# Attention over eight batches: the order of the units at a change of batches

## The chip, the cores and the metric

The kernel runs on one core of one Trainium2 chip. The metric is the device time of one execution in microseconds, as the median of several; lower is better. The engines are TensorE (PE, with its weight loads PEld), VectorE (DVE), ScalarE (ACT), GpSimd (POOL) and SyncE (SP, which here only starts DMAs). Each runs its own instructions in the order of the program, and waits on semaphores that the others raise.

## The reference, cut to what matters

The whole program is two layers on 8 x 1024 tokens of width 256: linear attention, a mixture of experts, then softmax attention, then a second mixture of experts, with a norm behind each. The change lies in the softmax attention of the second layer and in the norms on both of its sides:

```python
x = _layernorm(x + _L0_ffn_ref(...))        # "norm_x2": the rows x2 that the attention reads
Q = X @ W_q + b_q; K = X @ W_k + b_k; V = X @ W_v + b_v
A = jax.nn.softmax(jnp.einsum('bsd,btd->bst', Q, K) * scale, axis=2)
x = _layernorm(x + jnp.einsum('bst,btv->bsv', A, V))   # "norm3": the rows x3
```

## The kernel before, in words

`stage_c` takes the eight batches of 1024 tokens one after the other, each as eight tiles of 128 rows. All products are made in three passes of split operands (a high part, and the rest as a low part), so every result in PSUM is first copied by ScalarE into its high part (L2013, L2048) and then subtracted by VectorE into its low part (L2128, L2130, L2196). A result is usable, and its PSUM bank free, only when VectorE's step is done.

Three lists of units are written out by hand, one each for TensorE, ScalarE and VectorE. The units of batch b are:

- `x2T` (b, half): eight transposes of the normed rows into columns (L2384), two banks; it waits for `norm_x2` of that half.
- `q` (b, 0 to 3): the queries; 0 and 1 are the first half of the tokens, 2 and 3 the second. Six matmuls each.
- `v` (b, 0 to 3): the values, two tiles each, two banks each.
- `score` (b, j): the scores of row tile j against all 1024 tokens, 12 matmuls over two banks of a ring of their own.
- `max`, `shift` (VectorE, L2201, L2206), then `exp` (ScalarE, L2053): the softmax of tile j.
- `turn` (b, j): eight transposes of its probabilities (L2446), two banks; it waits for `exp`.
- `mix` (b, j): 24 matmuls with the values; VectorE adds the result to the rows (L2220) and takes their statistics (L2222).
- `stats2` (VectorE, L2230): the statistics of one row tile of the next batch, whose rows GpSimd has combined; `ln2` (L149 and following): 16 short instructions that make the scales of the next batch's norm out of all eight; `norm_x2` (ScalarE, L2009): four activations on half of its rows.
- `weigh` (ScalarE, L2071) and `keep` (L2065): gates on the experts' results and on the rows of a batch to come.
- `logits`, `route_a`, `route_b`, `route_c` (VectorE): the routing of the batch before.

All results other than scores go through one ring of four PSUM banks, in TensorE's order; each `v` begins on an even bank. So a unit waits for VectorE to free the bank used four places earlier.

GpSimd has a fixed order too. For each batch b it adds a bias, starts the gathers of the experts' results for row tiles 0 and 1 of batch b + 1, then waits at

```python
beside(("q", b, 3) if b else ("v", 0, 1))
```

until TensorE has finished the last queries of batch b. Behind it stand the gathers of tiles 2 and 3, `scale_rows` (the scales of norm3), `mark_rows` (from batch 2 on), and eight times `add_results` with, for the first four, the gather of a further tile (L1854). `add_results` (L1862, L1864) finishes a row tile of batch b + 1, and `stats2` waits for it. In the steady part of a batch the three lists repeat score, turn, mix for one tile after the other; on VectorE the statistics of tiles 2 to 4 stand behind tile 2's mix and those of tiles 5 and 6 ahead of `max` 5.

Of the kernel before, what the change touches and what calls it, by code (L numbers as in the profile page):

```python
# [1324 lines left out]
def stage_c(nc, d, ident, weights, slots, gates, x_first, x_second, x_third, late, results_stored, wqk_raw, wqk_in):  # L1325
# [71 lines left out]
    def tensor_order():  # L1397
        units = [("x2T", 0, 0), ("q", 0, 0), ("q", 0, 1), ("x2T", 0, 1), ("q", 0, 2), ("q", 0, 3), ("score", 0, 0),
                 ("v", 0, 0), ("score", 0, 1), ("v", 0, 1), ("v", 0, 2), ("v", 0, 3), ("turn", 0, 0)]
        for b in range(BATCHES):  # L1400
            n = b + 1
            for j in range(TILES - 3):
                units += [("score", b, j + 2), ("turn", b, j + 1), ("mix", b, j)]
                if j == (1 if b == LAST else 2) and b > 1:
                    units.append(("pos", b - 2))
            if b < LAST:
                units += [("score", b, 7), ("turn", b, 6), ("x2T", n, 0), ("mix", b, 5), ("x2T", n, 1), ("q", n, 0), ("q", n, 1),
                          ("turn", b, 7), ("mix", b, 6), ("score", n, 0), ("q", n, 2), ("q", n, 3),
                          ("mix", b, 7), ("v", n, 0), ("score", n, 1), ("v", n, 1), ("v", n, 2), ("v", n, 3), ("turn", n, 0)]
            else:  # L1410
                units += [("score", b, 7), ("turn", b, 6), ("mix", b, 5), ("turn", b, 7), ("mix", b, 6), ("pos", b - 1), ("x3T", 0), ("mix", b, 7)]
        for u in range(UNITS):
            ups = [("up", u, k) for k in range(UPS)]
            units += ups[0:2] + ([("out", u - 1)] if u else []) + ups[2:4] + ([] if u else [("scoreT", 0)]) + [("latent", u)] + ups[4:UPS] + experts_of(u)
        return units + [("out", UNITS - 1)]


    def scalar_order():
        def beginning(n):
            last = n == LAST  # L1420
            return [("v", n, 0), ("exp", n, 0), ("v", n, 1), ("exp", n, 1), ("v", n, 2), ("v", n, 3), ("turn", n, 0)] + ([] if last else [("weigh", n + 1, 0)])

        units = [("norm_x2", 0, 0), ("x2T", 0, 0), ("gate_weights",), ("norm_x2", 0, 1), ("q", 0, 0), ("q", 0, 1), ("x2T", 0, 1), ("q", 0, 2), ("q", 0, 3)]
        units += [("keep", 1, 0), ("keep", 1, 1)] + beginning(0)
        for b in range(BATCHES):
            n, p = b + 1, b - 1
            keep = [("keep", n + 1, 0), ("keep", n + 1, 1)] if n < LAST else []
            weigh = [("weigh", n, t) for t in range(TILES)] if b < LAST else [None] * TILES
            norm3 = [[("norm3", p, h)] if b else [] for h in range(2)]
            units += [("turn", b, 1), ("exp", b, 2)] + weigh[1:3] + ([("odds", p)] if b else [])  # L1430
            units += [("turn", b, 2), ("exp", b, 3)] + weigh[3:5]
            units += [("turn", b, 3), ("exp", b, 4)] + weigh[5:8]
            units += [("turn", b, 4), ("exp", b, 5)] + norm3[0]
            if b < LAST:
                units += [("turn", b, 5), ("exp", b, 6), ("norm_x2", n, 0), ("turn", b, 6), ("exp", b, 7), ("norm_x2", n, 1), ("x2T", n, 0), ("x2T", n, 1), ("q", n, 0), ("q", n, 1)] + \
                         norm3[1] + [("turn", b, 7), ("q", n, 2), ("q", n, 3)] + keep + beginning(n)
            else:
                units += norm3[1] + [("turn", b, 5), ("exp", b, 6), ("turn", b, 6), ("exp", b, 7), ("norm3", EARLY_POST, 0), ("odds", EARLY_POST), ("turn", b, 7), ("x3T", 0)]
        for u in range(UNITS):
            for k in range(UPS + 1):  # L1440
                units += ([("relu", u, k)] if k < UPS else []) + ([("square", u, k - 1)] if k else [])
                if k == 3:
                    units.append(("latent", u))
                if u == 0 and k == 2:
                    units += [("norm3", LATE_POST, 0), ("odds", LATE_POST)]
            for k in range(picks(u)):
                units.append(("high", u, k))
                if u and k == 2:
                    units.append(("norm4", u - 1))
                if 0 < u < UNITS - 1 and k == 3:  # L1450
                    units.append(("x3T", u + 1))
            units.append(("comb", u))
            if u == 0:
                units.append(("x3T", 1))
        return [unit for unit in units if unit] + [("norm4", UNITS - 1)]


    def vector_order():
        def beginning(n):
            return [("v", n, 0), ("shift", n, 0), ("max", n, 1), ("shift", n, 1), ("v", n, 1), ("v", n, 2), ("v", n, 3), ("turn", n, 0)]  # L1460

        units = [("q", 0, 0), ("q", 0, 1), ("x2T", 0, 1), ("max", 0, 0), ("q", 0, 2), ("q", 0, 3), ("factor", 1)] + beginning(0)
        for b in range(BATCHES):
            n, p = b + 1, b - 1
            stats = [("stats2", n, t) for t in range(TILES)] if b < LAST else [None] * TILES
            route = [[(kind, p)] if b else [] for kind in ("logits", "route_a", "route_b", "route_c")]
            ready = [("pos", b - 2)] if b > 1 else []
            if b < LAST:
                before = [[], [], [], stats[5:7], []]
                between = [route[0], stats[0:2], ready + stats[2:5], stats[7:8] + [("ln2", n)], []]  # L1470
            else:
                before = [[], route[1], route[2], route[3], []]
                between = [route[0], ready, [], [], []]
            for j in range(TILES - 3):
                units += before[j] + [("max", b, j + 2), ("shift", b, j + 2), ("turn", b, j + 1), ("mix", b, j)] + between[j]
            if b < LAST:
                units += [("max", b, 7), ("shift", b, 7), ("turn", b, 6), ("x2T", n, 0), ("mix", b, 5), ("x2T", n, 1), ("q", n, 0), ("q", n, 1)] + route[1] + \
                         [("turn", b, 7), ("mix", b, 6)] + route[2] + ([("factor", n + 1)] if n < LAST else []) + \
                         [("max", n, 0), ("q", n, 2), ("q", n, 3), ("mix", b, 7)] + route[3] + beginning(n)
            else:  # L1480
                units += [("max", b, 7), ("shift", b, 7), ("logits", EARLY_POST), ("turn", b, 6), ("mix", b, 5), ("turn", b, 7), ("route_a", EARLY_POST),
                          ("mix", b, 6), ("pos", b - 1), ("x3T", 0), ("route_b", EARLY_POST), ("route_c", EARLY_POST), ("mix", b, 7)]
        for u in range(UNITS):
            ups = [("square", u, k) for k in range(UPS)]
            if u == 0:
                units += [("score_et", 0)] + ups[0:1] + [("ln3", LATE_POST)] + ups[1:3] + [("scoreT", 0), ("logits", LATE_POST)] + ups[3:4] + [("latent", 0)] + ups[4:5] + \
                         [("route_a", LATE_POST)] + ups[5:6] + [("route_b", LATE_POST)] + ups[6:7] + [("route_c", LATE_POST)] + ups[7:UPS]
            else:
                units += ups[0:3] + [("out", u - 1, 0), ("out", u - 1, 1)] + ups[3:4] + [("stats4", u - 1, 0), ("stats4", u - 1, 1)] + ups[4:5] + [("latent", u)] + \
                         [("stats4", u - 1, 2), ("stats4", u - 1, 3)] + ups[5:6] + ([("score_et", u + 1)] if u < UNITS - 1 else []) + ups[6:UPS] + [("ln4", u - 1)]  # L1490
            for k in range(picks(u) + 1):
                units += ([("scale", u, k)] if k < picks(u) else []) + ([("product", u, k - 1)] if k else [])
                if u == 0 and k == PICKS + 1:
                    units.append(("pos", LATE_POST))
                if 0 < u < UNITS - 1 and k in (4, 5):
                    units.append((("x3T", "scoreT")[k - 4], u + 1))
            units.append(("comb", u))
            if u == 0:
                units += [("x3T", 1), ("score_et", 1), ("scoreT", 1)]
        return [unit for unit in units if unit] + [("out", UNITS - 1, 0), ("out", UNITS - 1, 1)] + [("stats4", UNITS - 1, t) for t in range(HTILES)] + [("ln4", UNITS - 1)]  # L1500
# [1081 lines left out]
```

## Time and profile before

| | before |
|---|---|
| median of 3 runs | 1870.33 us (1868.12 to 1870.88) |
| the profiled execution: its own time | 1861.84 us |
| its span | 1860.1 us |
| the attention's batches, batch to batch | 68.5 to 70.8 us each |
| TensorE, VectorE, ScalarE, GpSimd busy | 94%, 65%, 47%, 54% of the span |

The profiled execution is 8.5 us shorter than the median of the runs; its time is its span and 1.7 us around it. Times in a timeline are counted from the span's start. A busy TensorE is a modelled end: matmuls overlap, so the distance from one start to the next is what one costs. In a timeline row the bracket gives the idle time before the instruction and the instruction that ended it.

### The profile page before, as it was taken

How to read it: one execution, taken by the hardware profiler on the slowest of the kernel's cores; microseconds unless marked ns; L12 is line 12 of the kernel's file. 1: busy time of each engine (PE TensorE's matmuls, PEld its weight loads, DVE VectorE, ACT ScalarE, POOL GpSimd, SP SyncE). 2: the span in 40 equal slices, each digit the busy share in tenths (PEclk: the TensorE clock that was granted, in tenths of full speed). 3: DMA queues.
4: the chain of work that ended last, by engine and by line, in shares of the span. 5: the costliest groups of instructions: out<-in, count | busy, mean ns of one | idle time of the engine just before them, and what ended most of it. 6: DMA issues, size and time to landing. Idle time of an engine off the chain costs nothing.

```text
span 1860.1 us, 32932 instructions
## 1 busy us (share of the span) xinstructions
PE 1741.6 (94%) x11383; PEld 1562.7 (84%) x11383; DVE 1215.1 (65%) x2981; ACT 871.8 (47%) x1642; POOL 1010.6 (54%) x1395
## 2 busy tenths in 40 slices
PE   7999997599999998999999999998899999999994
PEld 7988896489999986898898888897788888888884
DVE  5788888644444465667767767778566756657664
ACT  4354543433333333556656656644344445444452
POOL 5367788531111044564676676635556666565664
PEclk9999998799999997999999999999899999999998
DMA  3212222332222156010222223101325234242340
GB/s 127 91 68 68 101 81 92 115 100 88 93 91 90 61 155 165 26 45 24 76 44 67 76 41 70 47 25 70 133 81 160 81 111 130 81 150 92 96 139 23
DMA packets 102629, 161.56 MB, mean 87 GB/s; under 512 B 14956, under 2 KB 74820, under 8 KB 101348
## 3 DMA queue, kind: packets, MB, share of 16 engines
q1 hardware_dynamic: 87028, 116.86, 19.5%
q0 software_dynamic: 15472, 43.05, 8.7%
q8 instruction: 73, 1.20, 0.3%
q14 instruction: 56, 0.46, 0.1%
HBM read 123.31 MB, written 36.55 MB: 86 GB/s over the span
## 4 chain that ended last, share of the span: by engine, by line
PE 54%; POOL 10%; DVE 6%; ACT 4%; issue 4%; DMA 1%; SPq 1%; POOLq 0%; DVEq 0%; ACTq 0%
PE c_ps L119 7%; PE c_ps L120 7%; PE c_ps L121 7%; PE b_ps L119 6%; PE b_ps L120 6%; PE b_ps L121 6%; PE c_ps L134 4%; PE c_ps L135 4%; PE c_ps L136 4%; POOL c_more_turned L1854 2%; POOL c_shared_place L1854 1%; PE c_ps L2384 1%; ACT c_shared_place L2053 1%; DVE c_neg_max L2201 1%; POOL c_shared_place L1862 1%
## 5 line engine op out<-in xcount | busy, mean ns | idle before, releaser
L1952 POOL TENSOR_TENSOR c_place<-c_shared_place,c_place 128x512 fp32r<-128x512 f32 x214 | 275.1, 1298 | 197.6 <-ACT c_place L2114 122.4
L1086 POOL DMA_INDIRECT b_xs<-x_rows,expert_tokens x56 | 57.3, 1023 | 194.4 <-PE b_ps L1277 174.4
L119 PE MATMUL c_ps<-c_place 128*128 128x264 f32 (+1 forms) x520 | 152.8, 294 | 6.0 <-DVE c_place L2154 3.6
L120 PE MATMUL c_ps<-c_place 128*128 128x264 f32 (+1 forms) x520 | 148.2, 285 | 0.0
L121 PE MATMUL c_ps<-c_place 128*128 128x264 f32 (+1 forms) x520 | 147.9, 284 | 0.0
L135 PE MATMUL c_ps<-c_downT_lo,c_place 128*128 128x256 f32 x512 | 143.5, 280 | 0.0
L134 PE MATMUL c_ps<-c_downT_hi,c_place 128*128 128x256 f32 x512 | 143.1, 279 | 0.1
L136 PE MATMUL c_ps<-c_downT_hi,c_place 128*128 128x256 f32 x512 | 143.1, 279 | 0.0
L2343 DVE SCALAR_TENSOR_TENSOR c_shared_place<-c_ps,c_shared_place 128x512 f32<-128x512 f32 x128 | 87.7, 686 | 78.9 <-ACT c_shared_place L2104 78.9
L2114 ACT ACTIVATE c_place<-c_shared_place 128x512 fp32r<-128x512 f32 x86 | 54.0, 630 | 157.9 <-DVE c_shared_place L2356 157.9
L119 PE MATMUL b_ps<-b_wout_hi,b_hT_hi 128*128 128x256 f32 x448 | 127.2, 284 | 0.0
L120 PE MATMUL b_ps<-b_wout_lo,b_hT_hi 128*128 128x256 f32 x448 | 126.8, 283 | 0.0
L121 PE MATMUL b_ps<-b_wout_hi,b_hT_lo 128*128 128x256 f32 x448 | 126.7, 283 | 0.0
L2104 ACT ACTIVATE c_shared_place<-c_ps 128x512 f32<-128x512 f32 x128 | 76.7, 599 | 90.2 <-PE c_ps L121 67.9
L1229 DVE SCALAR_TENSOR_TENSOR b_hT_lo<-b_ps,b_hT_hi 128x512 fp32r<-128x512 f32 x112 | 76.0, 688 | 50.9 <-ACT b_hT_hi L1137 50.9
L119 PEld LDWEIGHTS c_ps<-c_place 128*128 128x128 f32 x520 | 98.9, 190 | 8.2 <-DVE c_place L2154 3.8
L119 PE MATMUL c_ps<-c_x3T_hi,c_upT_hi 128*128 128x512 f32 x256 | 102.0, 398 | 1.5 <-DVE c_shared_place L2343 1.5
L2201 DVE TENSOR_REDUCE c_neg_max<-c_ps 128x1 f32<-128x1024 f32 x64 | 78.0, 1219 | 38.7 <-PE c_ps L121 38.7
L120 PE MATMUL c_ps<-c_x3T_lo,c_upT_hi 128*128 128x512 f32 x256 | 101.8, 398 | 0.0
L121 PE MATMUL c_ps<-c_x3T_hi,c_upT_lo 128*128 128x512 f32 x256 | 101.7, 397 | 0.0
L119 PE MATMUL c_ps<-c_turned,c_place 128*128 128x512 f32 x256 | 101.4, 396 | 0.0
L121 PE MATMUL c_ps<-c_turned,c_place 128*128 128x512 f32 x256 | 100.1, 391 | 0.0
(552 smaller groups left out, 6111.2 us busy)
## 6 DMA issues: line engine op xcount, KB each, us to landing
c_turned<-score_rows SPq DMA_DIRECT2D x7, 1280.0 KB, 6.7
b_win_raw<-xT SPq DMA_DIRECT2D x8, 1024.0 KB, 6.5
a_x_rows<-x SPq DMA_DIRECT2D x8, 1024.0 KB, 5.4
x_rows<-a_x SPq DMA_DIRECT2D x8, 1024.0 KB, 4.5
b_win_raw<-w_in SPq DMA_DIRECT2D x7, 1024.0 KB, 5.3
b_wout_raw<-w_out SPq DMA_DIRECT2D x7, 1024.0 KB, 5.8
c_turned<-score_rows SPq DMA_DIRECT2D x9, 768.0 KB, 4.7
expert_results<-b_results SPq DMA_DIRECT2D x13, 512.0 KB
```

Source lines behind the costliest of these rows:

```text
L119: pe.matmul(out, lh, rh, start=(j == 0), stop=False)
L120: pe.matmul(out, lh, rl, start=False, stop=False)
L121: last = pe.matmul(out, ll, rh, start=False, stop=(j == len(terms) - 1))
L134: pe.matmul(out, lh, rh, start=(start and j == 0), stop=False)
L135: pe.matmul(out, lh, rl, start=False, stop=False)
L136: last = pe.matmul(out, ll, rh, start=False, stop=(stop and j == len(terms) - 1))
L1086: pool.indirect_dma_start(xs[:, t, :], None, d["x1"], bass.IndirectOffsetOnAxis(ap=inv[:, e * TILES + t:e * TILES + t + 1], axis=0), bound ...
L1229: v.scalar_tensor_tensor(hT_lo[:, h, k, :], ps[:, bank, :], 0.0, f32(hT_hi[:, h, k, :]), ALU.max, ALU.subtract).then_inc(bank_free, 1)
L1952: pool.tensor_tensor(hid_lo[:, at, :], square[:, n % RING, :], f32(hid_hi[:, at, :]), ALU.subtract).then_inc(hid_split, 1)
L2104: act.activation(relu[:, m % RELU_RING, :], bank_of((("up", u, k), 0)), ACT.Relu).then_inc(relu_up, 1)
L2201: v.tensor_reduce(neg_max[:, j:j + 1], ps[:, bank:bank + 2, :].rearrange("p a n -> p (a n)"), AX.X, ALU.max, negate=True).then_inc(max_fou ...
L2343: v.scalar_tensor_tensor(square[:, n % RING, :], bank_of((("up", u, k), 0)), 0.0, relu[:, m % RELU_RING, :], ALU.max, ALU.mult).then_inc(h ...
```

## The change

It reorders units at each of the seven changes of batches; no instruction is added or removed. On TensorE `mix` 5 goes ahead of the first `x2T` of the next batch, `mix` 6 and `turn` 7 between the two `x2T`, and `mix` 7 ahead of the first scores and of `q` 2 and 3 of the next batch, instead of behind them. ScalarE takes the second `norm_x2` ahead of `exp` 7, and the high part of `turn` 7 between those of the two `x2T`. VectorE follows the same order, takes `ln2` behind `max` and `shift` of tile 6 instead of ahead of them, and takes the low part of `mix` 7 right behind `route_a`, with `route_b` behind it. GpSimd's and SyncE's lists are the same.

```diff
@@ tensor_order @@
-                units += [("score", b, 7), ("turn", b, 6), ("x2T", n, 0), ("mix", b, 5), ("x2T", n, 1), ("q", n, 0), ("q", n, 1),
-                          ("turn", b, 7), ("mix", b, 6), ("score", n, 0), ("q", n, 2), ("q", n, 3),
-                          ("mix", b, 7), ("v", n, 0), ("score", n, 1), ("v", n, 1), ("v", n, 2), ("v", n, 3), ("turn", n, 0)]
+                units += [("score", b, 7), ("turn", b, 6), ("mix", b, 5), ("x2T", n, 0), ("mix", b, 6), ("turn", b, 7), ("x2T", n, 1), ("q", n, 0), ("q", n, 1),
+                          ("mix", b, 7), ("score", n, 0), ("q", n, 2), ("q", n, 3),
+                          ("v", n, 0), ("score", n, 1), ("v", n, 1), ("v", n, 2), ("v", n, 3), ("turn", n, 0)]
@@ scalar_order @@
-                units += [("turn", b, 5), ("exp", b, 6), ("norm_x2", n, 0), ("turn", b, 6), ("exp", b, 7), ("norm_x2", n, 1), ("x2T", n, 0), ("x2T", n, 1), ("q", n, 0), ("q", n, 1)] + \
-                         norm3[1] + [("turn", b, 7), ("q", n, 2), ("q", n, 3)] + keep + beginning(n)
+                units += [("turn", b, 5), ("exp", b, 6), ("norm_x2", n, 0), ("turn", b, 6), ("norm_x2", n, 1), ("exp", b, 7), ("x2T", n, 0), ("turn", b, 7), ("x2T", n, 1), ("q", n, 0), ("q", n, 1)] + \
+                         norm3[1] + [("q", n, 2), ("q", n, 3)] + keep + beginning(n)
@@ vector_order @@
-                between = [route[0], stats[0:2], ready + stats[2:5], stats[7:8] + [("ln2", n)], []]
+                between = [route[0], stats[0:2], ready + stats[2:5], stats[7:8], []]
             for j in range(TILES - 3):
-                units += before[j] + [("max", b, j + 2), ("shift", b, j + 2), ("turn", b, j + 1), ("mix", b, j)] + between[j]
+                scales = [("ln2", n)] if b < LAST and j == TILES - 4 else []
+                units += before[j] + [("max", b, j + 2), ("shift", b, j + 2)] + scales + [("turn", b, j + 1), ("mix", b, j)] + between[j]
             if b < LAST:
-                units += [("max", b, 7), ("shift", b, 7), ("turn", b, 6), ("x2T", n, 0), ("mix", b, 5), ("x2T", n, 1), ("q", n, 0), ("q", n, 1)] + route[1] + \
-                         [("turn", b, 7), ("mix", b, 6)] + route[2] + ([("factor", n + 1)] if n < LAST else []) + \
-                         [("max", n, 0), ("q", n, 2), ("q", n, 3), ("mix", b, 7)] + route[3] + beginning(n)
+                units += [("max", b, 7), ("shift", b, 7), ("turn", b, 6), ("mix", b, 5), ("x2T", n, 0), ("mix", b, 6), ("turn", b, 7), ("x2T", n, 1), ("q", n, 0), ("q", n, 1)] + route[1] + \
+                         [("mix", b, 7)] + route[2] + ([("factor", n + 1)] if n < LAST else []) + \
+                         [("max", n, 0), ("q", n, 2), ("q", n, 3)] + route[3] + beginning(n)
```

## Rows read from the trace of the kernel before

**Rows 1.** The page, first part: busy time, share of the span, instructions.
```profile
PE 1741.6 (94%) x11383; PEld 1562.7 (84%) x11383; DVE 1215.1 (65%) x2981; ACT 871.8 (47%) x1642; POOL 1010.6 (54%) x1395
```

**Rows 2.** TensorE's waits, 740 to 1260 us: total us, times, longest.
```profile
PE c_ps L2446 <- ACT c_shared_place L2053: 3.4, 6, 1.4
...
PE c_ps L2384 <- DVE c_turned L2128: 2.4, 7, 0.4
...
PE c_ps L2384 <- ACT b_wout_raw L2009: 1.7, 2, 0.9
```

**Rows 3.** Timeline of TensorE, change 4 to 5: start, us, line, count, idle.
```profile
1038.68 1.04 PE L2446 MATMUL c_ps<-ident,c_shared_place 128*128 128x128 f32 x8
...
1045.23 1.09 PE L2446 MATMUL c_ps<-ident,c_shared_place 128*128 128x128 f32 x8
...
1052.39 1.09 PE L2446 MATMUL c_ps<-ident,c_shared_place 128*128 128x128 f32 x8 [0.41 <-ACT c_shared_place L2053]
...
1054.35 1.09 PE L2384 MATMUL c_ps<-ident,b_wout_raw 128*128 128x128 f32 x8 [0.87 <-ACT b_wout_raw L2009]
...
1055.65 0.36 PE L119 MATMUL c_ps<-c_place 128*128 128x264 f32 x1 [0.21 <-DVE c_place L2128]
...
1060.27 0.47 PE L119 MATMUL c_ps<-c_turned,c_wqk_hi 128*128 128x512 f32 x1
...
1069.62 0.39 PE L119 MATMUL c_ps<-c_turned,c_wqk_hi 128*128 128x512 f32 x1
...
1072.37 0.28 PE L119 MATMUL c_ps<-c_place 128*128 128x264 f32 x1
...
1075.27 0.29 PE L119 MATMUL c_ps<-c_wv_hi,c_turned 128*128 128x274 f32 x1
...
1088.25 1.04 PE L2446 MATMUL c_ps<-ident,c_shared_place 128*128 128x128 f32 x8
```

**Rows 4.** Timeline of VectorE, same change; the last row from batch 5.
```profile
1042.06 0.43 DVE L2230 BATCH_NORM_STATS2 c_pre_stats<-b_wout_raw 128x6 f32<-128x256 f32 x1 [1.08 <-POOL b_wout_raw L1864]
...
1046.65 0.18 DVE L149 TENSOR_TENSOR c_tmp<-c_pre_stats 128x8 f32<-128x8 f32 x1
...
1049.54 1.22 DVE L2201 TENSOR_REDUCE c_neg_max<-c_ps 128x1 f32<-128x1024 f32 x1
...
1054.83 1.28 DVE L2128 TENSOR_TENSOR c_place<-c_ps,c_place 128x512 fp32r<-128x512 f32 x2
...
1092.24 0.49 DVE L2220 SCALAR_TENSOR_TENSOR b_wout_raw<-c_ps,c_row_inv,b_wout_raw 128x264 f32<-128x264 f32 x1 [0.97 <-PE c_ps L121]
```

**Rows 5.** Timeline of ScalarE, same change; the last row from batch 5.
```profile
1043.97 1.12 ACT L2053 ACTIVATE c_shared_place<-c_ps,c_shift_s 128x1024 f32<-128x1024 f32 x1 [1.72 <-DVE c_shift_s L2206]
...
1051.13 1.12 ACT L2053 ACTIVATE c_shared_place<-c_ps,c_shift_s 128x1024 f32<-128x1024 f32 x1 [3.02 <-DVE c_shift_s L2206]
...
1052.23 2.06 ACT L2009 ACTIVATE b_wout_raw<-b_wout_raw,c_pre_shift,c_pre_scale 128x256 f32<-128x256 f32 x4
...
1088.88 1.09 ACT L2013 ACTIVATE c_place<-c_ps 128x512 fp32r<-128x512 f32 x2 [1.76 <-PE c_ps L2446]
```

**Rows 6.** Timeline of GpSimd: batch 1, then the change 4 to 5 and batch 5.
```profile
810.91 0.74 POOL L1862 TENSOR_TENSOR c_shared_place<-c_shared_place 128x256 f32<-128x256 f32 x1 [3.80 <-ACT c_shared_place L2071]
...
1073.32 0.99 POOL L1854 DMA_INDIRECT c_more_turned<-expert_results,c_slots  x1 [3.64 <-PE c_ps L121]
...
1113.62 0.64 POOL L1864 TENSOR_TENSOR b_win_raw<-b_win_raw,c_more_turned 128x256 f32<-128x256 f32 x1
```

**Rows 7.** GpSimd's waits, 1073.3 to 1114.3 us.
```profile
POOL c_more_turned L1854 <- issue: 2.6, 6, 1.1
...
POOL c_shared_place L1854 <- issue: 1.7, 2, 1.4
```

**Rows 8.** Stretches, batch to batch: length, busy per engine, granted clock, DMA.
```profile
769.57:838.06 68.49, 66.90 (x441) 60.29 (x440) 44.60 (x105) 39.48 (x79) 36.09 (x48) 1.00 0.11 32
...
975.90:1045.23 69.33, 67.31 (x444) 60.34 (x443) 50.07 (x134) 42.67 (x86) 47.64 (x76) 1.00 0.26 63
```

## The prediction, made before the changed kernel was run

> **What bounds the kernel now.** I read the page first: TensorE is busy 94% of the span [rows 1], so any idle time of its own looks like a gain. Then its waits over the attention's batches [rows 2]: 3.4 us on `exp` ahead of a `turn`, 2.4 us on the low part of `x2T`, and 0.9 us on `norm_x2` at each of the seven changes (the row of one buffer stands for four alike, seven waits together), with 1.5 us at `mix` 5: some 13 us in all. Almost all of it lies at the changes, which is where the edit works.
>
> Third, the timeline of one change, from batch 4 to 5 [rows 3]. Let T be the start of `turn` 5, 1045.23. The cycle ahead of it (turn 4, mix, score 6) took 6.55 us. From T the same cycle should end at 1051.78; `turn` 6 starts at 1052.39, 0.6 us late. The first `x2T` follows 1.96 us after that, the first values of the next batch at 1075.27, T + 30.04. What TensorE issues in that time is worth: cycle 6.55; `mix` 7 alone 2.90 (1072.37 to 1075.27); 12 wide matmuls 2.75 (`q` 2 and 3, 1069.62 to 1072.37); so turn and mix 6.55 - 2.75 = 3.80, eight transposes 0.90. In sum 6.55 + 3.80 + 0.90 + 3.80 + 0.90 + 2.75 (`q` 0, 1) + 2.75 (score) + 2.75 (`q` 2, 3) + 2.90 = 27.10. TensorE is idle 2.94 us in a change.
>
> Why: `ln2` takes 2.89 us of VectorE (1046.65 to 1049.54) and holds up `max` 6 [rows 4]; `exp` 6 so starts at 1051.13 [rows 5], `turn` 6 behind it 1.26 later, then `norm_x2`, then `x2T`.
>
> Fourth, what comes round again. GpSimd waits 3.64 us until the last queries are done (their last matmul ends its issue at 1072.37), starts a gather at 1073.32, and from there to its last add at 1113.62 [rows 6] waits for no other engine: its gaps are issue gaps of the kind shown and pauses behind its own adds [rows 7]. Its last tiles hold VectorE: the statistics of tile 6, at 1042.06, had waited 1.08 us for it, and `max` 5 stands right behind [rows 4]. Then `exp` 5 at 1043.97, and 1.26 us later, at 1045.23, T [rows 3, 5]. So T came exactly when GpSimd's chain let it, while TensorE got there at the same moment (the cycle of 6.55 shows no wait). There are two loops of one length: TensorE's own, and queries 3, GpSimd, statistics, `exp` 5, `turn` 5. The second has 69.33 [rows 8] - 27.14 = 42.19 us from the end of queries 3 to T. In the next batch an issue gap of 1.4 us [rows 7] came straight through as a wait of TensorE, the longest one of rows 2. That is how I know the loop binds.
>
> **The change, part by part.** `max` 6 swaps places with `ln2`: it starts at 1046.65, `exp` 6 2.89 us earlier, at 1048.24, so `turn` 6 has no wait at T + 6.55. The low part of `turn` 5 behind them stays where it was, as the three take the same sum. `ln2` ends about 1051.0, `norm_x2` of the first half takes 2.0 to 1053.1 [rows 5], and `x2T`, now behind `mix` 5, wants it at T + 10.35 = 1055.58: hidden with 2.5 us to spare. Its cover is `mix` 5. Then ScalarE has 1.1 for `turn` 6, 2.0 for the second `norm_x2`, 1.2 for `exp` 7: 1057.4, wanted by `turn` 7 at T + 14.15 = 1059.38. Hidden too, by 2 us; without the swap behind `norm_x2` it would be 4.
>
> A new wait: the first queries take the bank of `turn` 7's first half, used four places before. `turn` 7 begins at 1059.38; ScalarE can copy half of it 0.63 later (1088.25 to 1088.88 [rows 3, 5]), takes 0.55, VectorE 0.64 (half of 1.28 [rows 4]), some 0.2 until TensorE goes on (a `mix` result was taken 0.2 after its last matmul, row of 1092.24): 2.02 against the 1.80 of sixteen transposes. Bounds: nothing, or 0.9 if the result of `mix` 6 and its statistics (0.49 and 0.43) hold VectorE at that moment. I take 0.3, near the computed 0.22. Behind it on TensorE stands everything; who waits for it in the end is GpSimd.
>
> `mix` 7 moves ahead of queries 2 and 3: 2.90 us in front of the event that GpSimd waits for. Removed idle time of 2.94 and added work of 2.90 cancel there: queries 3 end at T + 27.10 + 0.3 = T + 27.4, where they ended at T + 27.14. The values come at T + 27.4, 2.64 us earlier. So TensorE's own loop gets shorter and GpSimd's longer by 0.26. GpSimd's 42.19 hold nothing that moves: the statistics of `mix` 7 and the routing that it reads come earlier than before. No DMA issue is moved on any queue, and SyncE's waits are on events not later than before by more than 0.3.
>
> **The sum,** as the shift of `turn` 5, batch by batch. Batch 1 is not tied to GpSimd: it waited there 3.80 us for ScalarE's `weigh` [rows 6], which goes with TensorE, and the batch is 68.49 long [rows 8], with no wait at `turn` 6 (idle 2.94 - 0.61 = 2.33 in such a change). So TensorE's gain counts: 2.33 - 0.3 = 2.0, of which I leave 0.6 in the values, whose fourth pair needs the bank of the second, which ScalarE takes behind `keep` and `exp` 0: -1.4 (bounds -0.7 and -2.0). In the change 1 to 2 queries 3 come at T + 27.4 where they came at T + 26.53: batch 2 at -0.5, and tied from there. Batches 3 to 6 lose 0.26 each: +0.5 in batch 6. Batch 7 has no gathers, so the last change keeps what TensorE gains: 2.64 less some 1.2 (the second bank of the first values is that of `q` 2, which VectorE frees behind `max` of the next batch, and again the fourth pair): -1.4, bounds -1.0 and -2.6. Together -0.9 us. Against the profiled execution's own time: 1861.84 - 0.9 = 1860.9; it stands 8.5 us under the median of the runs, and I carry the difference over: 1870.33 - 0.9 = 1869.4. TensorE's granted clock is 1.00 in these stretches [rows 8], that is 2.4 GHz, and the idle time is too little for me to expect another.
>
> Its own range: best, -2.0 in batch 1, no new wait (+0.57, then nothing), -2.6 at the end: -4.0, 1866.3. Worst, -0.7, +0.57, 0.9 a batch in five, -1.0: +3.4, 1873.7.
>
> **Rivals.** Faster: GpSimd's loop has slack that I don't see (its gathers start earlier in other executions, or the tie at T was chance), and TensorE's time alone counts. Then each of seven changes gives between 1.4 (as in batch 1) and all that the timeline shows, five times 2.64 and twice 2.0: -9.8 to -17.2, 1860.5 to 1853.1. For it: 94% busy, and the tie to within 0.03 us; the runs differ from the profiled one by 8.5 us, so their balance may differ. Against it: the statistics' waits on GpSimd just ahead of T, and the 1.4 us gap that came through. The Trainium skill, Perfetto Trace Analysis, "Optimization Strategies", tells to keep the matmul engine as highly used as possible and to optimize what blocks it; by that alone the change would be this case. The loop through GpSimd is the reason that I don't follow it.
>
> Slower: the bank of `turn` 7. One late link (ScalarE's copy behind `exp` 7, VectorE's behind the low part of `x2T` and the result of `mix` 6) and the first queries wait 1.5 instead of 0.3. Each of five tied batches then pays 1.2 more: -0.9 + 6.0 = +5.1, 1875.4. It decides from 1.2 us of wait on, where 5 x 0.9 - 0.9 = +3.6 reaches what can be told. For it: three of VectorE's units stand close there. Against: `exp` 7 has 2 us to spare.
>
> **How the numbers follow.** Chances: forecast 0.58, faster rival 0.27, slower rival 0.15. The time is the forecast's, 1869.4. The range reaches down to the near end of the faster rival, 1860.5, and up to 1874.5. A measurement can tell about 0.2%, 3.7 us, from no change. Under 1866.6: the faster rival and the last of my own range, 0.30; above 1874.1: 0.13; between, 0.57.
>
> **What would show it.** In the profile after: no wait at `turn` 6 and ahead of either `x2T`; `exp` 6 some 1.6 us behind the start of `max` 6, ahead of `ln2`; queries 3 end 27.4 us behind `turn` 5; the values right behind them; and in batches 2 to 6 a new wait of TensorE on `exp` 5 at `turn` 5, 1.5 to 2.5 us each, with batches still 69 to 70 us long. If `turn` 5 has no wait and the batches are near 67.5, the faster rival holds and my step on GpSimd's loop failed. If queries 3 come more than 28.3 behind `turn` 5, the slower one does.

## The result: a quarter of a per cent slower, by the clock behind a wait that was foreseen

| | before | changed |
|---|---|---|
| median of 20 runs each | 1867.33 us (1861.74 to 1872.48) | 1873.60 us (1865.74 to 1879.64) |
| ratio, 95% interval | | 1.0028 (1.0016 to 1.0040) |
| the profiled execution's span | 1860.1 us | 1872.5 us |

The interval excludes no change: the kernel is some 5 us slower. The forecast was 0.9 us faster.

TensorE's waits over the attention's batches in the changed kernel (total us, times, longest), against [rows 2]. The lines of the changed kernel's file are one further down, so L2447 is L2446 of before (L2449 with the fillers):

```profile
PE c_ps L2447 <- ACT c_shared_place L2054: 11.3, 5, 3.4
PE c_ps L119 <- DVE c_place L2197: 5.4, 8, 1.7
PE c_ps L119 <- DVE c_place L2131: 2.2, 5, 0.5
PE c_ps L119 <- DVE c_place L2129: 1.4, 7, 0.2
```

The waits ahead of `x2T` and of `turn` 6 are gone. In their place stands one wait of about 2 us at `turn` 5 (L2447 on `exp`) in each of batches 2 to 6, 3.4 in batch 5. Of the 5.4 us on L2197, 2.7 are two waits at batch 0's values that the kernel before has too (1.70 and 1.03); the rest is the fourth pair of the values at the changes, 0.9 us in the first two, at most 0.2 in the others. The timeline of TensorE at the change from batch 2 to 3, which answers to [rows 3]; `turn` 5 starts at 911.79:

```profile
911.79 1.09 PE L2447 MATMUL c_ps<-ident,c_shared_place 128*128 128x128 f32 x8 [1.79 <-ACT c_shared_place L2054]
...
918.36 1.04 PE L2447 MATMUL c_ps<-ident,c_shared_place 128*128 128x128 f32 x8
...
922.14 1.04 PE L2385 MATMUL c_ps<-ident,c_x_fourth 128*128 128x128 f32 x8
...
928.03 0.47 PE L119 MATMUL c_ps<-c_turned,c_wqk_hi 128*128 128x512 f32 x1 [0.20 <-DVE c_place L2129]
...
939.28 0.29 PE L119 MATMUL c_ps<-c_wv_hi,c_turned 128*128 128x274 f32 x1
```

`turn` 6 follows at T + 6.57, `x2T` at T + 10.35, the first queries wait 0.2 for `turn` 7's bank, and queries 3 end and the values begin at T + 27.49. Forecast: 6.55, 10.35, 0.3, 27.4. The next `turn` 5 starts at 981.52, 42.24 us behind the end of queries 3, where the prediction had 42.19. On the other engines the order is as described, VectorE's scales behind `max` 6 (914.54 behind 913.10) and ScalarE's `norm_x2` behind them, against [rows 4, 5]:

```profile
914.54 0.16 DVE L149 TENSOR_TENSOR c_tmp<-c_pre_stats 128x8 f32<-128x8 f32 x1
```

```profile
914.66 1.12 ACT L2054 ACTIVATE c_shared_place<-c_ps,c_shift_s 128x1024 f32<-128x1024 f32 x1
...
917.53 2.08 ACT L2010 ACTIVATE c_x_fourth<-c_x_fourth,c_pre_shift,c_pre_scale 128x256 f32<-128x256 f32 x4 [1.67 <-DVE c_pre_shift L98]
```

GpSimd still waits for queries 3, and from there on for no other engine, as in [rows 6, 7]:

```profile
940.24 1.00 POOL L1855 DMA_INDIRECT c_more_turned<-expert_results,c_slots  x1 [2.96 <-PE c_ps L121]
```

Then the part that was not forecast. The same place in batch 4:

```profile
1052.79 1.48 PE L2447 MATMUL c_ps<-ident,c_shared_place 128*128 128x128 f32 x8 [2.00 <-ACT c_shared_place L2054]
...
1060.93 1.03 PE L2447 MATMUL c_ps<-ident,c_shared_place 128*128 128x128 f32 x8
```

From `turn` 5 to `turn` 6 are 8.14 us with no wait of TensorE between them: 1.6 more than in batch 2 for the same instructions. The stretches show why; the columns are length, busy time of the engines, granted clock, DMA:

```profile
1052.79:1056.00 3.21, 3.21 (x17) 3.21 (x18) 2.93 (x9) 3.21 (x7) 2.60 (x3) 0.59 0.39 131
1056.00:1060.90 4.90, 4.90 (x29) 4.41 (x28) 4.28 (x18) 2.94 (x6) 0.05 (x1) 0.92 0.08 31
```

Behind the wait the granted clock is at half (1.2 GHz instead of 2.4) for some 3.5 us. In batch 3 it is 0.52 from 981.50 to 985.00, and 0.99 from there to `turn` 6. The matmuls of a mix, issued every 0.12 us elsewhere, are issued every 0.22 here. Batch to batch:

```profile
911.79:981.52 69.73, 66.82 (x442) 60.50 (x442) 49.32 (x134) 42.49 (x86) 47.69 (x76) 1.00 0.27 62
981.52:1052.79 71.27, 68.42 (x443) 62.10 (x443) 49.41 (x134) 42.63 (x86) 47.66 (x76) 0.98 0.28 61
1052.79:1125.46 72.67, 68.39 (x442) 62.08 (x442) 49.90 (x134) 42.60 (x86) 47.59 (x76) 0.97 0.28 60
1125.46:1196.51 71.05, 68.23 (x443) 61.88 (x443) 49.41 (x134) 42.63 (x86) 47.68 (x76) 0.98 0.31 61
```

The starts of `turn` 5, each counted from that of batch 0 in its own execution (which takes out whatever differs ahead of the change), side by side with the forecast's shift:

| batch | before | changed | shift | forecast |
|---|---|---|---|---|
| 1 | 68.49 | 67.23 | -1.26 | -1.4 |
| 2 | 137.15 | 136.62 | -0.53 | -0.5 |
| 3 | 206.33 | 206.35 | +0.02 | -0.25 |
| 4 | 275.66 | 277.62 | +1.96 | 0 |
| 5 | 346.48 | 350.29 | +3.81 | +0.25 |
| 6 | 415.77 | 421.34 | +5.57 | +0.5 |
| 7, `turn` 0 | 455.12 | 460.38 | +5.26 | -0.9 |

Up to batch 3 it runs as forecast. From there each batch adds 1.8 to 1.9, of which 1.4 to 1.6 are the slow stretch behind `turn` 5 (8.19, 8.14, 7.96 and 8.17 us to `turn` 6 in batches 3 to 6, against 6.57). It is not caught up later, because it goes round the loop: in these batches queries 3 end at T + 28.8 to 29.1, and the next `turn` 5 follows 42.2 us behind them (43.6 ahead of batch 5, with the issue gap of 1.4), as before. The 5.3 us at the end agree with the measured ratio. The other 7.1 us between the two spans lie outside: 5.6 ahead of batch 0's `turn` 5 and 1.5 behind `turn` 0 of batch 7.

### The profile page after: what moved, and what is told of

Read it like the earlier page. It is cut to its first block, busy times and chain, and to the rows that moved or that the text cites. A ratio compares the mean times of both kernels' runs of the same rounds, so it can differ in the third digit from the quotient of the medians.

```text
span 1872.5 us, 32929 instructions
## 1 busy us (share of the span) xinstructions
PE 1748.0 (93%) x11380; PEld 1573.5 (84%) x11383; DVE 1209.8 (65%) x2981; ACT 871.2 (47%) x1642; POOL 1008.9 (54%) x1395
## 4 chain that ended last, share of the span: by engine, by line
PE 62%; POOL 9%; DVE 4%; issue 3%; ACT 2%; DMA 1%; POOLq 0%; SPq 0%; ACTq 0%; DVEq 0%
PE c_ps L119 9%; PE c_ps L120 9%; PE c_ps L121 9%; PE b_ps L119 6%; PE b_ps L120 6%; PE b_ps L121 6%; PE c_ps L134 4%; PE c_ps L135 4%; PE c_ps L136 4%; POOL c_more_turned L1855 2%; PE c_ps L2447 2%; POOL c_shared_place L1855 1%; PE c_ps L2385 1%; POOL c_pool_tmp L98 1%; POOL c_shared_place L1863 1%
## 5 line engine op out<-in xcount | busy, mean ns | idle before, releaser
L119 PE MATMUL c_ps<-c_place 128*128 128x264 f32 (+1 forms) x520 | 154.8, 298 | 4.6 <-DVE c_place L2155 3.6
L120 PE MATMUL c_ps<-c_place 128*128 128x264 f32 (+1 forms) x520 | 150.1, 289 | 0.0
L121 PE MATMUL c_ps<-c_place 128*128 128x264 f32 (+1 forms) x520 | 149.5, 287 | 0.0
L2014 ACT ACTIVATE c_place<-c_ps 128x512 fp32r<-128x512 f32 x128 | 69.2, 592 | 76.0 <-PE c_ps L2447 76.0
L119 PE MATMUL c_ps<-c_turned,c_place 128*128 128x512 f32 x256 | 101.4, 396 | 0.0
```

What stands on the lines that cost most here:

```text
L119: pe.matmul(out, lh, rh, start=(j == 0), stop=False)
L120: pe.matmul(out, lh, rl, start=False, stop=False)
L121: last = pe.matmul(out, ll, rh, start=False, stop=(j == len(terms) - 1))
L2014: act.activation(out, bank_of((unit, g)), func, **kw).then_inc(hi_done, 1)
```

## The experiments

Each is named by its edit, and its ratio is to the kernel before on the same chip.

**Filler matmuls ahead of `turn` 5.** If the clock is the loss, keeping TensorE busy in the wait should take it away without making anything start earlier.

```diff
                 elif kind == "turn":
                     _, b, j = unit
+                    if j == 5 and 0 < b < LAST:
+                        keep_busy(pe, opened(unit), zeros, 6)
                     pe.wait_ge(exp_done, TILES * b + j + 1)
```

`keep_busy` issues matmuls on zeros, whose result nobody reads. Expected with six, three and one of them:

> The changed kernel, and in batches 1 to 6 six wide matmuls on zeros ahead of TensorE's wait for exp 5, into the bank that turn 5 takes next (about 0.23 us each, 1.4 us; a wait of 2.0 to 2.1 us becomes one of about 0.6). Clock theory: the 2 us wait lets the granted clock fall to half behind it, which costs 1.6 us in each of batches 3 to 6; with the filler the clock stays at 1.00, turn 5 to turn 6 is 6.55 us again, and the kernel comes to about 1 us below the kernel before (ratio 0.9995). Rival, the loss is the longer loop through GpSimd itself: the filler changes nothing, ratio 1.003.

> As fill6, with three filler matmuls (0.7 us), so that a wait of some 1.3 us is left in batches 3, 4 and 6. Clock theory: a wait of 1.79 us in batch 2 of the changed kernel had no slow stretch behind it, so 1.3 has none either, and the time is that of fill6 (ratio 0.9995), or 1.6 us more where batch 5's longer wait is still above 2 us. Rival, loss in proportion to the idle time: half of the way back, ratio 1.0015. Rival, the loop itself: 1.003.

> The changed kernel with one filler matmul (0.23 us) ahead of turn 5 in batches 1 to 6: a wait of about 1.8 us instead of 2.0 in batches 3, 4 and 6. Clock theory by the length of the wait: 1.74 and 1.79 us in batch 2 left the clock at 1.00, so batches 3, 4 and 6 are at 6.55 from turn 5 to turn 6 again, batch 5 (some 3.3 or less) undecided; ratio 0.9995 to 1.0005. Rival, the place decides and not the length: they keep 8.1 and the ratio stays 1.003.

Measured: six 1.0005 (0.9990 to 1.0019), three 1.0008 (0.9992 to 1.0025), one 1.0018 (1.0005 to 1.0031). With six, in batch 3:

```profile
976.76 1.09 PE L2449 MATMUL c_ps<-ident,c_shared_place 128*128 128x128 f32 x8 [0.65 <-ACT c_shared_place L2054]
...
983.33 1.04 PE L2449 MATMUL c_ps<-ident,c_shared_place 128*128 128x128 f32 x8
```

and the stretch between them, with the granted clock at 1.00:

```profile
976.76:983.33 6.57, 6.57 (x45) 6.04 (x45) 5.88 (x23) 4.91 (x10) 2.68 (x3) 1.00 0.23 85
```

`turn` 5 to 6 is 6.57, and the batches are 69.6 to 71.1 us long instead of 71.1 to 72.7: `turn` 0 of batch 7 comes 455.3 us after batch 0's `turn` 5, 5.1 less than in the changed kernel and 0.2 more than in the kernel before. (In batch 1, which doesn't wait there, the filler costs its own 1.3 us; without that it would be 1.1 ahead of the kernel before, near the forecast's 0.9.) So matmuls of no use, 1.4 us of them, give back the loss: it was the clock. With the clock kept, the longer loop through GpSimd takes back what TensorE gained, and the kernel is where it was.

With one filler, batch 3, then batch 5:

```profile
983.11 1.09 PE L2449 MATMUL c_ps<-ident,c_shared_place 128*128 128x128 f32 x8 [1.99 <-ACT c_shared_place L2054]
989.68 1.04 PE L2449 MATMUL c_ps<-ident,c_shared_place 128*128 128x128 f32 x8
...
1123.79 1.97 PE L2449 MATMUL c_ps<-ident,c_shared_place 128*128 128x128 f32 x8 [3.44 <-ACT c_shared_place L2054]
```

Batches 3, 4 and 6 waited 1.94 to 1.99 us and kept the clock, batch 5 waited 3.44 and lost it (8.05 to `turn` 6). With three, batch 5:

```profile
1125.79 1.09 PE L2449 MATMUL c_ps<-ident,c_shared_place 128*128 128x128 f32 x8 [2.85 <-ACT c_shared_place L2054]
1132.37 1.04 PE L2449 MATMUL c_ps<-ident,c_shared_place 128*128 128x128 f32 x8
```

2.85 us of wait and 6.58 to `turn` 6: the clock stayed. It is at 1.00 from `turn` 5 to 6 in all five batches with three fillers, so the loss is not in proportion to the idle time. So the length of the last wait does not decide by itself. What one filler matmul ahead of it changes is not settled. Nor is the time with one filler explained: the profiled execution is 0.6 us longer than before from batch 0's `turn` 5 to `turn` 0 of batch 7, as expected of one fall, but the ratio of 1.0018 is above the 0.9995 to 1.0005 expected. The mean granted clock of whole executions was 0.0033 under the kernel before on the same chip with one filler, 0.0004 with six and 0.0002 with three, and 0.0032 in the changed kernel run once more (below). So the other executions with one filler may have lost the clock more often than the profiled one; no trace of them is kept.

**The changed kernel once more.**

> The changed kernel once more, beside the next three. Clock theory: ratio 1.002 to 1.004; behind those waits at turn 5 that a profile shows with a stretch of clock under 1.00, turn 5 to turn 6 is 8.1 us, behind the others 6.55; which of them it is may differ from execution to execution, since in the run with three filler matmuls a wait of 2.85 us had no slow stretch behind it. If all four of batches 3 to 6 show it again, it hangs on the place and not on chance.

Measured 1.0037 (1.0023 to 1.0051). Its profile has waits of 1.74, 1.96, 2.04, 3.44 and 1.96 in batches 2 to 6, and 6.56, 8.14, 8.12, 8.18, 8.13 us to `turn` 6: the same four stretches again. It is no accident of one execution.

**GpSimd released later in the kernel before.** Is the fall peculiar to the new order?

```diff
-                    beside(("q", b, 3) if b else ("v", 0, 1))
+                    beside(("v", b, 0) if b else ("v", 0, 1))
```

> The kernel before with GpSimd released later, by the first values of the batch instead of queries 3, some 4.4 us on. Theory of the loop: batches 2 to 6 get 4.4 us longer, with a wait of about 4.4 at turn 5. Clock theory: behind each such wait the granted clock falls and turn 5 to turn 6 is 1.6 us longer than the 7.15 of before (or than 6.5, as VectorE's late start also moves the wait of turn 6), although nothing of the change is in this kernel; 25 to 32 us in all. If the clock stays at 1.00, the slow stretch is peculiar to the changed order.

The one execution of it took 1879.89 us, with waits of 3.3 to 5.0 at `turn` 5 of batches 2 to 6. Batch 3:

```profile
983.96 1.94 PE L2446 MATMUL c_ps<-ident,c_shared_place 128*128 128x128 f32 x8 [3.48 <-ACT c_shared_place L2053]
992.14 1.03 PE L2446 MATMUL c_ps<-ident,c_shared_place 128*128 128x128 f32 x8
```

```profile
983.96:986.96 3.00, 3.00 (x14) 3.00 (x15) 2.59 (x12) 2.87 (x6) 2.39 (x3) 0.51 0.39 140
```

Five falls in five batches (granted clock 0.69 to 0.80 from `turn` 5 to 6), 8.1 to 9.2 us to `turn` 6, and nothing of the change in it. The five batches that end at `turn` 5 of batches 2 to 6 are 19.9 us longer in sum, less than the 25 to 32 I had put down. In three of them `x2T` starts at T + 9.1, where it started before: the old order waits for `norm_x2` at that place, and that wait hides the slow stretch. In the other two it starts 0.8 to 0.9 later. In the changed order `mix` 5 stands there, nothing is hidden, and the same fall costs 1.6.

**GpSimd released earlier** (beside_q1). The same line with `("q", b, 1)`, in the changed kernel and, as control, in the one before.

> The changed kernel with GpSimd's wait in front of the gathers of tiles 2 and 3 on queries 1 instead of queries 3. Theory of GpSimd's loop: that wait goes, the bias and the first four gathers end about turn 5 + 26.7, so the loop gets some 1.7 us shorter, 68.0 us; the wait at turn 5 shrinks from 2.0 to 0.3, no slow stretch; 8 to 10 us below the kernel before (ratio 0.995). Rival, the wait at turn 5 has another source: as the changed kernel, 1.003.

> The kernel before with the same edit to GpSimd's wait, as the control of beside_q1. TensorE's own loop was as long as GpSimd's, so only what hung on GpSimd alone goes: the wait of 1.4 us in batch 5 and some 0.5 at turn 6 in batches 2 to 6: 3 to 4 us below the kernel before (ratio 0.998). The change itself is then worth 5 us where GpSimd doesn't bind. Rival, GpSimd's earlier gathers disturb the rest: 1.000 or more.

Measured 0.9939 (0.9925 to 0.9953) with the change, 0.9979 (0.9966 to 0.9992) without. The control is as expected (0.998); with the change it is 11 us where I expected 8 to 10. In the changed kernel four of the five waits at `turn` 5 are gone, the fifth is 0.82 us (batch 5):

```profile
PE c_ps L2447 <- ACT c_shared_place L2054: 0.8, 1, 0.8
```

Its batches are 67.3 to 68.4 us long. One line on GpSimd, which changes no work, turns the edit from 5 us lost into 11 won; against the control it is worth 7 to 8, where I expected 5. So the loop through queries 3 and GpSimd was what held the changed kernel.

**`mix` 7 behind queries 2 and 3 again** (mix7late). The same lever from the other side: let queries 3 come 2.9 us earlier. TensorE's list is shown; VectorE's moves the same way.

```diff
-                          ("mix", b, 7), ("score", n, 0), ("q", n, 2), ("q", n, 3),
-                          ("v", n, 0), ("score", n, 1), ...
+                          ("score", n, 0), ("q", n, 2), ("q", n, 3),
+                          ("mix", b, 7), ("v", n, 0), ("score", n, 1), ...
```

> The changed kernel with mix 7 put back behind queries 2 and 3, on TensorE and VectorE. Theory of the loop through GpSimd: queries 3 end 2.9 us earlier, at about turn 5 + 24.5, so GpSimd's loop is 24.5 + 42.2 = 66.7 us and no longer binds; no wait of 2 us at turn 5, no slow stretch, batches of 66.7 to 67.3 us: 12 to 17 us below the kernel before (ratio 0.991 to 0.9935). Rival, GpSimd's loop doesn't hang on queries 3 (or the wait at turn 5 comes from elsewhere): as the changed kernel, 1.003.

Measured 0.9972 (0.9956 to 0.9988): won, but a third of what I expected (4.0 us from batch 0's `turn` 5 to `turn` 0 of batch 7). The waits at `turn` 5 are gone but for batch 5's 1.3, as the loop says; in their place:

```profile
PE c_ps L119 <- DVE c_place L2131: 10.9, 7, 1.6
```

The first scores of the next batch now stand right behind queries 0 and 1 and wait 1.6 us for VectorE's low part of query 1. I had not looked at what `mix` 7 was hiding.

**`ln2` alone,** in the kernel before:

> The kernel before with the move of ln2 behind max and shift of tile 6 alone. exp 6 comes 2.9 us earlier, so turn 6 doesn't wait; norm_x2 can start when ln2 ends, 1.1 us earlier than before, and so x2T and queries 3: both loops get 1.1 us shorter in each change, 7 to 8 us in all (ratio 0.996), with no new wait at turn 5. Rival, the move pays only together with the mixes: ratio 1.000.

Measured 0.9971 (0.9953 to 0.9988). `x2T` comes at T + 7.4 instead of 8.5 in the first two changes, at 7.7 to 7.9 instead of 9.0 to 9.1 in the others, but `mix` 5 behind it then waits 1.2 to 1.3 for `turn` 6's bank, where it waited 0.2; queries 3 come only 0.35 earlier:

```profile
PE c_ps L119 <- DVE c_place L2129: 9.0, 7, 1.3
```

From batch 0's `turn` 5 to `turn` 0 of batch 7 are 452.7 us, 2.4 less than before. The timed 5.4 us are more than that; a part of it may be chance. One move on one engine is better than the whole edit.

**All four queries in a row** (q4), then the scores, then `mix` 7, on all three engines; TensorE's list:

```diff
-                          ("mix", b, 7), ("score", n, 0), ("q", n, 2), ("q", n, 3),
+                          ("q", n, 2), ("q", n, 3), ("score", n, 0), ("mix", b, 7),
```

> The changed kernel with all four queries in a row behind the second x2T, then the first scores of the next batch, then mix 7, on all three engines. Theory of the two loops: queries 3 end at turn 5 + 21.8, so GpSimd's loop is 64 us and has slack; the scores find their queries split while queries 2 and 3 run, so the 1.6 us wait of mix7late doesn't come; no wait at turn 5, batches of 66.7 to 67.3 us: 12 to 16 us below the kernel before (ratio 0.9915 to 0.9935). Rival, VectorE's row of six low parts behind one another makes TensorE wait at the queries for banks: ratio 0.996 to 0.998, as mix7late.

Measured 0.9939 (0.9923 to 0.9956), median 1854.28 us: queries 3 at T + 21.8, the values at T + 27.4, one wait at `turn` 5 in all (0.9, batch 5), clock 1.00. That is 11 to 12 us won, a little under the 12 to 16 expected. A new wait keeps back some 6 us:

```profile
PE c_ps L119 <- DVE c_place L2196: 6.1, 6, 1.0
```

It is the fourth pair of the values, behind VectorE's `route_c` and low parts. So I moved `route_c` behind them (q4c):

> q4 with route_c of VectorE moved from ahead of the first low part of the values to behind the last, ahead of turn 0 of the next batch. In q4 TensorE waits 1.0 us for a bank at the fourth pair of the values in six changes; if route_c (1.5 us) in front is the cause, about 0.8 of it goes each time: 4 to 5 us under q4 (ratio 0.991). If it only moves the wait to turn 0 or to GpSimd's mark_rows, which reads route_c's result, as q4 (0.994).

Measured 1.0073 (1.0053 to 1.0094): 14 us slower than the kernel before and 25 slower than q4, the rival's step (a wait moved to `mark_rows`) at a price that I had put at nothing. The wait at the values is gone in these changes, as intended; but GpSimd reads the result of `route_c` in `mark_rows`, once a batch:

```profile
954.03 0.24 POOL L1901 TENSOR_TENSOR b_wout_raw<-b_wout_raw 128x24 f32<-128x24 f32 x1 [3.92 <-DVE b_wout_raw L2297]
```

and so everything behind it is late, with waits of 4.1 to 5.7 at `turn` 5 and the clock at half behind each (8.0 to 9.1 us to `turn` 6):

```profile
PE c_ps L2446 <- ACT c_shared_place L2053: 22.6, 5, 5.7
```

The two best versions, beside_q1 and q4, are 0.6% under the kernel before.

## Why the prediction was wrong, by its own steps

- *TensorE is idle 2.94 us in a change, and the edit removes it.* Right: no wait between `turn` 5 and the first queries, values at T + 27.4 to 27.5 where the clock stayed.
- *The swap of `max` 6 and `ln2`, and the covers of `norm_x2` and `exp` 7.* Right: no wait at `turn` 6, at `turn` 7 or ahead of either `x2T`.
- *A new wait at the first queries, 0.3.* It is 0.2.
- *`mix` 7 stands in front of the event that GpSimd waits for, so its loop gets 0.26 longer and TensorE waits for `exp` 5.* Right where the clock stayed: queries 3 at T + 27.4 to 27.5, 42.2 us from there to the next `turn` 5, waits of 1.8 to 2.1 against 1.5 to 2.5 (3.4 in batch 5, where the issue gap of 1.4 comes on top), and both levers on GpSimd's loop move the time the right way.
- *The shifts of batches 1 and 2.* Within 0.15 us. Batch 3 is 0.27 off: where the clock stays, as with six fillers, a tied batch loses 0.26 to 0.46 us, where I had 0.26. The last change gains 1.9 us there where I had 1.4, so the two misses nearly cancel.
- *"TensorE's granted clock is 1.00 in these stretches, and the idle time is too little for me to expect another."* This is the step that failed. The edit did not remove the idle time of tied batches: it took away four waits of 0.2 to 0.9 us and put a single one of 2 us in their place, in a kernel whose rows at 1.00 all came with waits of at most 1.4. Behind that one the clock fell, at 1.4 to 1.6 us in each of four batches: some 6 us, against a sum that had +0.5. I had forecast these waits, and priced each at its own length. The batches of 69 to 70 us became 71.1 to 72.7.
- The slower rival (the queries' bank, +5.1 us) is not what happened: that wait is 0.2. That its price is near the measured 5 us is chance. Its sign misleads too: queries 3 come later than T + 28.3 in batches 3 to 6, as I had set down for it, but they do so because the clock fell behind `turn` 5.

On this a page speaks, which I had not weighed: the Trainium skill, Perfetto Trace Analysis, "Matmul Optimizations", says that the matmul engine scales its power with use, so matmuls should run back to back in batches. The trace agrees, 8.14 against 6.57 us for the same instructions. Here the idle time of the kernel before, 2.94 us a change with no wait over 0.9 (1.4 in batch 5), left the clock at 1.00 where 2 us in one piece did not.

## What to carry to other kernels

Before you move work for an engine, look for the loop that comes back to it: the event that releases a slower engine must not get later, and work moved ahead of that event costs the loop its own length (`mix` 7, 2.90 us). Where a stall moves, ask not only how long it is but whether it now stands in one piece: here several short waits that left TensorE's clock alone gave way to one that halved it for 3.5 us. If the wait can't be avoided, try cheap matmuls in it: three and six kept the clock in all five batches, one in four of five, and with one a timed loss of 0.2% was left.

## What the runs showed of the hardware that I had not expected

- In two executions of the changed kernel all six waits of 1.96 to 2.06 us and both of 3.44, in an otherwise full stretch, had the granted clock at half behind them, for some 3.5 us; 1.74 and 1.79 had not. In the kernel before with GpSimd released later and in q4c all ten waits, 3.3 to 5.7 us, had it too. With one filler matmul ahead of the wait 1.94 to 1.99 had no fall in three batches, and with three of them 2.85 had none. What decides between them stays open.
- The way to batch 0's `turn` 5, the same program in all these kernels, took 769.2 to 779.6 us in thirteen profiled executions. Ten microseconds of spread ahead of the change are twice what the change itself does. The four executions at 769.2 to 770.5 had a granted clock of 0.95 in their first 370 us, the nine at 773.5 to 779.6 had 0.93 or 0.94. The profiled execution of the kernel before (769.6) was near the fast end, which agrees with its lying under its median. A start counted from a fixed event in the same execution resolves tenths of a microsecond where the total needs twenty runs.
